# Sixteen attention heads: loops written out in full, and the output weights' scaling moved from GpSimd to ScalarE

### Which function is being tuned?

```python
D, H, P, E, K, F = (1024, 16, 64, 8, 2, 512)
q = _rope(jnp.einsum('bsd,hdp->bhsp', x, Wq))
k = _rope(jnp.einsum('bsd,hdp->bhsp', x, Wk))
gv = _gate(x, Wsel_v)
v = jnp.einsum('bsd,bhse,hedp->bhsp', x, gv, Wv)
att = jax.nn.softmax(jnp.einsum('bhsp,bhtp->bhst', q, k) / np.sqrt(P), axis=-1)
o = jnp.einsum('bhst,bhtp->bhsp', att, v)
go = _gate(x, Wsel_o)
return jnp.einsum('bhsp,bhse,hepd->bsd', o, go, Wo)
```

### What does the change do?

The loops over heads of DVE, ACT and PE become plain Python loops, so that every head is written out and `h` is a constant in each wait and address; POOL and the DMA queue keep theirs. For the output weights, the two scaling passes of each chunk go from POOL to ACT, at four places in the head's order, and POOL only subtracts. The count of the semaphore `w_split` stays at three per chunk. The projections' weights are split as before. The diff without the lines that only change their indentation:

```diff
+            def split(c):
+                return [("split", 0, KD + c)]
+
...
-            order += max_(1) + values(6)
-            order += sc(1, 0, 1) + rough(4) + values(7) + sc(1, 2, 3) + rough(5) + values(8) + max_(2) + sc(1, 4)
+            order += split(0) + max_(1) + values(6)
+            order += sc(1, 0, 1) + split(1) + rough(4) + values(7) + sc(1, 2, 3) + split(2) + rough(5) + values(8) + max_(2) + sc(1, 4) + split(3)
...
             def split_outputs(h):
 
-                pool.wait_ge(o_ready, PER_HEAD * h + LATE)
                 for c in range(KD, n_chunks):
-                    pool.wait_ge(w_in[c % 2], 16 * (n_chunks // 2 * h + c // 2 + 1))
-                    split(wo_hi[:, c - KD, :], wo_lo[:, c - KD, :], stage[:, c % 2, :], w_split,
-                          SPLIT * n_chunks * h + SPLIT * c, split_gate)
+                    pool.wait_ge(w_split, SPLIT * n_chunks * h + SPLIT * c + 2)
+                    pool.tensor_tensor(wo_lo[:, c - KD, :], stage[:, c % 2, :], wo_hi[:, c - KD, :], ALU.subtract)\
+                        .then_inc(w_split, 1)
...
-            with dve.Fori(0, H // UNROLL) as g:
-                for q in range(UNROLL):
-                    h = UNROLL * g + q
+            for h in range(H):
...
-            with act.Fori(0, H // UNROLL) as g:
-                for q in range(UNROLL):
-                    h = UNROLL * g + q
+            for h in range(H):
...
+                def high_outputs(c):
+
+                    if c == KD:
+                        act.wait_ge(o_ready, PER_HEAD * h + LATE)
+                    act.wait_ge(w_in[c % 2], 16 * ((KD + PAIRS) // 2 * h + c // 2 + 1))
+
+                    before = SPLIT * (KD + PAIRS) * h + SPLIT * c
+                    act.wait_ge(w_split, before)
+                    act.activation(wo_hi[:, c - KD, :], stage[:, c % 2, :], ACT.Copy, scale=SW).then_inc(w_split, 1)
+                    act.wait_ge(w_split, before + 1)
+                    act.activation(stage[:, c % 2, :], stage[:, c % 2, :], ACT.Copy, scale=SW).then_inc(w_split, 1)
...
+                    if what == "split":
+                        high_outputs(n)
...
-            with pe.Fori(0, H // UNROLL) as g:
-                for q in range(UNROLL):
-                    h = UNROLL * g + q
+            for h in range(H):
```

More of the change, by code:

```diff
@@ L56 @@
 CHN = CH * T
-UNROLL = 4
 Q_LO, Q_HI, MAXC, K_LO, K_HI, K_HI2, TOKW = 0, 64, 128, 132, 196, 260, 328
@@ L1040, in _ @@
             dve.sem_inc(og_pair_ready, 2 * CH)
-            with dve.Fori(0, H // UNROLL) as g:
-                for q in range(UNROLL):
-                    h = UNROLL * g + q
[L1044 to L1148, removed]
-                        if what == "weights":
-                            p_low(j, n)
-                        if what == "normalise":
-                            normalise(j)
-                        if what == "turn outputs":
-                            gated(j)
-                        if what == "output":
-                            add_out(j, n)
-                    chain.leave(0)
@@ new lines, in _, with rotate, table, values @@
+            for h in range(H):
+                def rotate(i):
+                    par = i % 2
+                    qk = qk32[:, par, :, :]
+                    half = NROT // 2
+                    def table(first, n):
+                        return rope[:, i:i + 1, first:first + n].to_broadcast([T, 2, n])
+                    dve.wait_ge(qk_pass, NT * h + i + 1)
+                    if i:
+                        dve.wait_ge(rope_ready, NT * h + i)
+                    dve.tensor_tensor(rot[:, 0, :, :], qk[:, :, 0:NROT], table(0, NROT), ALU.mult)
+                    dve.tensor_tensor(rot[:, 1, :, 0:half], qk[:, :, half:NROT], table(NROT, half), ALU.mult)
+                    chain.step(dve.tensor_tensor(rot[:, 1, :, half:NROT], qk[:, :, 0:half], table(NROT + half, half),
+                                                 ALU.mult))
+                    dve.tensor_tensor(qk32[:, par, :, 0:NROT], rot[:, 0, :, :], rot[:, 1, :, :], ALU.add)\
+                        .then_inc(rope_ready, 1)
+                def values(i):
+                    par = i % 2
+                    dve.wait_ge(values_ready, NT * h + i + 1)
+                    gate = gv[:, i:i + 1, ds(EX * h, EX)].rearrange("p o e -> p (o e)").unsqueeze(2)
+                    chain.step(dve.tensor_tensor(vprod[:, :, :], ps[0:T, values_bank(i), :].rearrange("p (e c) -> p e c", e=EX),
+                                                 gate.to_broadcast([T, EX, P]), ALU.mult))
+                    dve.tensor_reduce(v32[:, par, :], vprod[:, :, :].rearrange("p e c -> p c e"), AX_X, ALU.add)\
+                        .then_inc(v32_ready, 1)
+                def low_qk(i):
+                    par = i % 2
+                    dve.wait_ge(tok_hi, NT * h + i + 1)
+                    dve.tensor_tensor(columns(tok[:, i, :], Q_LO, K_LO, P), qk32[:, par, :, :],
+                                      columns(tok[:, i, :], Q_HI, K_HI, P), ALU.subtract).then_inc(tok_ready, 1)
+                def low_values(i):
+                    dve.wait_ge(vt_hi, NT * h + i + 1)
+                    dve.scalar_tensor_tensor(vt[:, i, 0:P], v32[:, i % 2, :], SQ / (SX * SW), vt[:, i, P:2 * P],
+                                             ALU.mult, ALU.subtract).then_inc(vt_ready, 1)
+                def take_kb(i):
+                    dve.wait_ge(qkT_ready, NT * h + i + 1)
+                    dve.tensor_copy(kb[0:P, i, 0:T], ps16[0:P, 4 + i % 2, 2 * PITCH:2 * PITCH + T]).then_inc(kb_ready, 1)
+                def row_max(i):
+                    dve.wait_ge(smax_ready, NT * h + i + 1)
+                    chain.done(dve.tensor_reduce(mx[:, 0:1], ps[0:T, 0:2, 0:4 * T], mybir.AxisListType.XY, ALU.max))
+                    chain.step(dve.tensor_reduce(mx[:, 1:2], ps[0:T, 2, 0:2 * T], AX_X, ALU.max))
+                    dve.tensor_scalar(tok[:, i, MAXC:MAXC + 1], mx[:, 0:1], mx[:, 1:2], -1.0 / SM, ALU.max, ALU.mult)\
+                        .then_inc(max_ready, 1)
+                def p_low(j, u):
+                    dve.wait_ge(exp_done, ONE + KU * NCK * h + KU * j + u + 1)
+                    dve.tensor_tensor(pT_lo[:, j % 2, 2 * u:2 * u + 2, :, 0:T], p_block(j, u),
+                                      pT_hi[:, j % 2, 2 * u:2 * u + 2, :, 0:T], ALU.subtract).then_inc(plo_ready, 1)
+                def add_out(j, n):
+                    dve.wait_ge(o_ready, output_count(h, j, n) + 1)
+                    into = acc[:, CH * j + n // 2, (n % 2) * HALF:(n % 2 + 1) * HALF]
+                    dve.scalar_tensor_tensor(into, ps[0:T, 6 + n % 2, :], 1.0 / (SQ * SW), into, ALU.mult, ALU.add)\
+                        .then_inc(acc_added, 1)
+                def normalise(j):
+                    values = ps[0:T, AV, 0:OT].rearrange("p (s c) -> p s c", s=CH)
+                    dve.wait_ge(av_ready, ONE + NCK * h + j + 1)
+                    chain.done(dve.reciprocal(rsum[:, :], values[:, :, 2 * P:2 * P + 1].rearrange("p s o -> p (s o)")))
+                    chain.step(dve.tensor_copy(o_low[:, :, :], values[:, :, 0:P]))
+                    chain.step(dve.tensor_tensor(o_sum[:, :, :], o_low[:, :, :], values[:, :, P:2 * P], ALU.add))
+                    dve.tensor_tensor(o32[:, :, :, :], o_sum[:, :, :].unsqueeze(2).to_broadcast([T, CH, 2, P]),
+                                      rsum[:, :].unsqueeze(2).unsqueeze(3).to_broadcast([T, CH, 2, P]), ALU.mult)\
+                        .then_inc(o32_ready, 1)
+                def gated(j):
+                    dve.wait_ge(ot_ready, NCK * h + j + 1)
+                    dve.wait_ge(go_in[j % 2], 32 * (((NCK + 1 - j % 2) // 2) * h + j // 2 + 1))
+                    for a in range(CH):
+                        oT = ps[:, AV, OT + a * T:OT + (a + 1) * T].unsqueeze(1).to_broadcast([128, PAIRS, T])
+                        dve.tensor_tensor(og32[:, :, a * T:(a + 1) * T], go_b[:, j % 2, :, a * T:(a + 1) * T], oT,
+                                          ALU.mult).then_inc(og_ready, 1)
+                    for a in range(CH):
+                        dve.wait_ge(og_hi_ready, CH * (NCK * h + j) + a + 1)
+                        dve.tensor_tensor(og_lo[:, j % 2, :, a, 0:T], og32[:, :, a * T:(a + 1) * T],
+                                          og_hi[:, j % 2, :, a, 0:T], ALU.subtract).then_inc(og_pair_ready, 1)
+                chain.enter(h, NT * 2 + NT * 2 + NCK * 3)
+                for what, j, n in head_order():
+                    if what == "project":
+                        if n < NT:
+                            rotate(n)
+                        if n >= 1:
+                            low_qk(n - 1)
+                    if what == "values":
+                        values(n)
+                        if n >= 1:
+                            low_values(n - 1)
+                        if n == NT - 1:
+                            low_values(n)
+                    if what == "turn":
```

(188 more changed lines are left out.)

170 lines of the change are left out of this document (removed).

### What did one profiled run look like?

One profiled execution on the slowest core, in us unless ns is written; L12 is line 12 of the kernel. 1 busy time (PEld: TensorE's weight loads), 2 busy tenths in 40 slices (PEclk: granted clock), 3 DMA queues, 4 the chain that ended last, 5 costly groups with the idle time before them and its releaser, 6 DMA issues.

```text
span 3226.7 us, 58976 instructions
## 1 busy us (share of the span) xinstructions
PE 2913.7 (90%) x20307; PEld 1657.5 (51%) x20307; DVE 2083.8 (65%) x4489; ACT 1023.9 (32%) x2243; POOL 834.3 (26%) x704
## 2 busy tenths in 40 slices
PE   2778886999999898999899999999999999989988
PEld 1434444564646454646454555555555454555544
DVE  7676575666665756575757575757575757575774
ACT  1222443232323322332323232323232323232354
POOL 6000103414040505050505050505050505050430
PEclk9888998999999999999999999999999999999999
DMA  3221126111111212121202020202020202020244
GB/s 109 75 62 56 59 69 141 45 48 47 46 49 44 59 34 59 33 63 29 69 23 73 21 72 20 72 21 72 20 72 21 72 20 79 14 79 14 85 91 120
DMA packets 94430, 182.13 MB, mean 56 GB/s; under 512 B 8450, under 2 KB 56118, under 8 KB 94012
## 3 DMA queue, kind: packets, MB, share of 16 engines
q1 hardware_dynamic: 46170, 120.90, 12.6%
q10 hardware_dynamic: 43794, 41.93, 5.5%
q0 software_dynamic: 4176, 15.49, 2.4%
HBM read 161.00 MB, written 22.40 MB: 57 GB/s over the span
## 4 chain that ended last, share of the span: by engine, by line
PE 73%; DVE 13%; issue 6%; ACT 4%; DVEq 2%; DMA 1%; ACTq 0%; POOL 0%; SPq 0%; POOLq 0%
PE ps L1658 25%; PE ps L1692 21%; PE ps L1677 7%; PE ps L1755 5%; PE ps L1740 2%; PE ps L1741 2%; PE ps L1832 2%; PE ps L1721 2%; DVE v L1071 2%; DVE h_hi L880 1%; DVEq L553 1%; ACT pT L1401 1%; PE ps L1529 1%; PE ps L1810 1%; DVE mx L1092 1%
## 5 line engine op out<-in xcount | busy, mean ns | idle before, releaser
L1658 PE MATMUL ps<-wo_hi,og_hi 128*128 128x512 f16 x1312 | 498.7, 380 | 2.6 <-DVE arena L1177 1.3
L1658 PE MATMUL ps<-wo_hi,og_lo 128*128 128x512 f16 x1312 | 498.0, 380 | 0.0
L1658 PE MATMUL ps<-wo_lo,og_hi 128*128 128x512 f16 x1312 | 497.6, 379 | 0.0
L1692 PE MATMUL ps<-wqkv_hi,xT_hi 128*128 128x512 f16 x1280 | 490.9, 384 | 0.0
L1692 PE MATMUL ps<-wqkv_lo,xT_hi 128*128 128x512 f16 x1280 | 490.6, 383 | 0.0
L1692 PE MATMUL ps<-wqkv_hi,xT_lo 128*128 128x512 f16 x1280 | 490.0, 383 | 0.0
L671 POOL TENSOR_SCALAR wo_hi<-stage 128x1024 f16<-128x1024 f32 x68 | 78.9, 1160 | 1582.7 <-PE ps L1658 1582.6
L1099 DVE TENSOR_TENSOR pT<-p,pT 125x500 f16<-125x500 f32 x400 | 358.6, 902 | 161.0 <-ACT pT L1401 159.8
L1399 ACT ACTIVATE p<-ps,consts 125x500 f32<-125x500 f32 x400 | 270.7, 677 | 364.2 <-PE ps L1741 280.5
L1069 DVE TENSOR_TENSOR vprod<-ps,gv 125x512 f32<-125x512 f32 x160 | 110.3, 690 | 424.3 <-PE ps L1692 424.2
L1383 ACT ACTIVATE vt<-v 125x64 f16<-125x64 f32 x160 | 41.0, 257 | 896.5 <-DVE v L1071 896.5
(11 more groups left out here) (266 smaller groups left out, 5371.6 us busy)
## 6 DMA issues: line engine op xcount, KB each, us to landing
stage<-wqkv SPq DMA_DIRECT2D x128, 320.0 KB, 3.0
go_b<-goT_dram ACTq DMA_DIRECT2D x160, 250.0 KB, 4.3
stage<-wo SPq DMA_DIRECT2D x64, 512.0 KB, 3.8
xb<-x SPq DMA_DIRECT2D x20, 448.0 KB
a_dram<-h_hi SPq DMA_DIRECT2D x10, 560.0 KB
h_lo<-a_dram SPq DMA_DIRECT2D x10, 560.0 KB
x_dram<-xb SPq DMA_DIRECT2D x10, 500.0 KB
x_dram<-rowvecs POOLq DMA_DIRECT2D x10, 500.0 KB, 21.7
```

What stands on the lines that cost most here:

```text
L1658: last = pe.matmul(ps[:, 6 + half, :], o_part_[:, j % 2, k, a, :], w_part[:, k, half * HALF:(half + 1) * HALF], start=(k == 0 and o_part_ ...
L1692: last = pe.matmul(ps[:, values_bank(i), :], x_part[:, k, i, :], w_part[:, k, 2 * P:WQKV], start=(k == 0 and x_part is xT_hi and w_part is ...
```

### How fast was the old version?

| what | us |
|---|---|
| median of three runs (lowest, highest) | 3220.37 (3213.52, 3228.55) |
| the profiled execution, its time | 3228.54 |
| the profiled execution, its span | 3226.7 |
| PE busy in the span | 2913.7 (90%) |
| DVE busy | 2083.8 (65%) |
| ACT busy | 1023.9 (32%) |
| POOL busy | 834.3 (26%) |
| one chunk of output weights on POOL, its three passes when undisturbed | 1.05, 1.05, 2.13 |
| mean granted TensorE clock, share of full | 0.971 |

### What happened to the run time?

| | before | changed |
|---|---|---|
| median us (lowest, highest) | 3223.34 (3213.52, 3228.55) | 3145.62 (3140.82, 3147.75) |
| span of the profiled execution | 3226.7 | 3144.1 |
| PE busy | 2913.7 | 2885.4 |
| span less PE busy | 313.0 | 258.7 |

Of the 82.6 us between the two spans 54.3 us are idle time of PE and 28.3 us are PE's own busy time, although it does the same matmuls.

A forecast was written before the change was run, and what follows sets the result against it. PE was taken to bound the heads, standing still only at a few handovers. About 35 us of row-maxima wait, 7.0 us of loop turns and 6 us of last-values wait gave 48 us: 3220 to 3172 us, range 3148 to 3198 us.

The forecast's parts named there:

- What bounds, and where: PE bounds the heads; its dearest stop, the transpose of the row maxima, waits 38.7 us for DVE; about 35 us go.
- The loop turns: PE's three waits at the turns of the loop over heads, 7.0 us in all, go.
- The wait for the last values: PE's 35.5 us wait loses an estimated 6 us; most stays, since POOL still splits the projections then.
- ACT's copies: Eight a head of about 1.06 us, 2.1 us at each place; ACT idles 5 to 7 us there, so PE is unaffected.
- The strongest case against: ACT's copies come late or wait for loads, holding back exponentials: 135 us added, less 7 us, 3348 us; slower had chance 0.05.

### Why was the prediction wrong?

**The main cause.** POOL (GpSimd) made three passes over each of the four chunks of output weights in one batch, and those passes met the subtractions of exponentials on DVE (VectorE) just ahead of the sixth row maxima of a head. Two pairs of subtractions took 2.61 and 3.58 us instead of 1.36 us, DVE was late with the maxima, and PE (TensorE), which bounds the heads, stood still 2.4 us in each of 16 heads, 38.7 us in all. The move of two of the three passes to ACT (ScalarE) at four places set POOL's remaining passes between DVE's subtractions, and the wait fell to 4.2 us. At the next stop, for the last values of the head, DVE's pass met a shorter pass of POOL, and that wait fell from 35.5 to 19.9 us. The rest of the gain is TensorE's clock, which was granted at half behind many of these stops: the heads' granted clock rose from 0.98 to 1.00, and PE's busy time fell by 28.3 us. With the move alone the kernel took 0.9747 of the time before; with POOL's passes only set apart in time and none taken from it, 0.9821; with a wait of 2.7 us a head put back into the changed kernel by DVE work alone, 0.9981.

**What bounds, and where: right.** The forecast named the transpose of the row maxima as the dearest stop of PE and POOL's timing as its reason. It expected 35 of 38.7 us to go; 34.5 us went. With POOL's passes only set apart in time the wait fell to 6.4 us, which shows that timing, and not the amount of POOL's work, made it.

**The loop turns: right in the trace, small in time.** The forecast took 7.0 us for them. The row is gone, and writing out the loops alone gave a ratio of 0.9987 (0.9975 to 0.9999), about 4 us.

**The wait for the last values: the term was too small.** The forecast gave it 6 us; it fell by 15.6 us, from 35.5 to 19.9 us. The DVE pass that PE waits for there is short, 0.21 us undisturbed, and pays for whichever POOL pass it meets. Before, in one head, it began at 1582.85 us beside POOL's subtraction of the projections' weights, and both ended at about 1584.1 us:

```profile
1582.85 1.27 DVE L1082 SCALAR_TENSOR_TENSOR vt<-v,vt 125x64 f16<-125x64 f32 x1 [0.19 <-ACT vt L1383]
...
1582.64 1.40 POOL L677 TENSOR_TENSOR wqkv_lo<-stage,wqkv_hi 128x640 f16<-128x640 f32 x1
```

In the changed kernel POOL's last subtraction of output weights, held back until ACT had made its copies, ends later relative to the values, and the pass meets the first, short pass of the projections' batch instead (DVE, then POOL):

```profile
1548.94 0.81 DVE L1081 SCALAR_TENSOR_TENSOR vt<-v,vt 125x64 f16<-125x64 f32 x2
...
1548.82 0.72 POOL L673 TENSOR_SCALAR wqkv_hi<-stage 128x640 f16<-128x640 f32 x1
```

The forecast reasoned that POOL would still be splitting the projections then, so most would stay; it did not ask which of the three passes DVE would meet.

**The clock: a term that was left out.** This is the step that put the time outside the range. The sum counted idle time only, 48 us, while PE's busy time fell by a further 28.3 us. Between 550 and 2780 us of the span 22 stretches at half clock, 78.5 us, became 3, 10.2 us; over the whole span 190.9 us at half clock became 133.8 us. The sign was in the trace before: behind a stop of 2.52 us for the row maxima matmuls started 0.42 us apart instead of 0.22 us.

The falls begin at more than one stop. In the kernel before, 7 of the 22 stretches begin at the stop for the row maxima, 14 at the stop for the last values or the stops for the outputs behind it, and one at a loop turn. For the row maxima it is shown by the changed kernel with DVE made late there, with POOL's work unchanged: a stop of 0.3 or 1.5 us brought a fall there in none of 16 heads, one of 2.7 us in 7, one of 4.3 us in all 16; the kernel before, with 2.5 us, had 7. A fall there made the next stop longer too: with the stop of 2.7 us, that for the last values took 2.23 us in the 7 heads with a fall and at most 1.25 us in the other 9. For the larger part, the falls at the last values, the evidence is weaker. With POOL's passes only set apart in time, PE's stop for the row maxima was down to 0.4 us, but that for the last values stayed at 1.95 us, and PE's busy time fell by 4.7 us only; with the move alone it was 1.25 us, and busy time fell by 26.6 us. These two kernels differ in POOL's work as well, and no run changed the stop for the last values alone, so its share of the clock is argued and not shown. Each count is of one execution.

**The sum again.** From the two traces: maxima 34.5, last values 15.6, loop turns 7.0, the transposed maxima's neighbour (rough scores waiting for the previous maximum) 6.5, clock 28.3, less 6.1 us of a longer wait for DVE's additions, is 85.8 us; the spans differ by 82.6 us. The rest is in waits that changed by under 5 us each.

**ACT's copies: right.** The strongest case against, that eight copies a head hold back the exponentials at 3348 us, did not come: they took 1.06 us each, and PE's waits for ACT's exponentials went from 9.0 to 8.2 us. The forecast said that ACT idles 5 to 7 us ahead of each batch of values; in the head shown it was 4.6 to 6.7 us, still twice what two copies take.

**What the move gives beyond the timing** is the difference between 0.9747 and 0.9821, some 24 us. In the two traces 22 us of it are PE's busy time: 5 stretches at half clock, 17.1 us, against 15, 75.1 us. In one head each, DVE's two passes over the last values took 1.40 us with the passes only set apart, where POOL's last subtraction of output weights ran into them by 0.64 us, and 0.70 us with the move, where that subtraction ended earlier. That this is the whole reason was not tried on its own.

### What carries over to other kernels?

When GpSimd does bulk work beside VectorE, look at when its passes run, not at its share of the span: here GpSimd was busy in 26% of the span, and moving two of its passes off one batch gave 2.5%, because that batch sat just ahead of a handover to the bounding engine; two added lines that spread the batch won 1.8% without moving any work. Price a short stop of TensorE in its idle time and in the matmuls behind it; where the timeline shows them at double spacing after the stop, take that into the sum. Count at which stop each fall of the clock begins: here the dearest wait had 7 of 22, and the stops after it, for the last values and the outputs, 14.

### What did the runs show of the hardware?

A VectorE pass that subtracts one SBUF operand from another and starts just after a GpSimd pass is not slowed in proportion: it stands until the GpSimd pass has ended and then runs at its own pace. Started at 1601.35 us beside a POOL pass from 1601.28 to 1603.40 us, it ended at 1603.94 us, 0.54 us behind it, where it takes 0.68 us alone. VectorE reductions of PSUM (1.19 us) and products that read PSUM (0.69 us) kept their time beside such POOL passes, and so did ACT's exponentials (0.68 us). The Trainium skill, in "SBUF — State Buffer", section "SBUF: two separate sides", calls the port pair of VectorE and GpSimd an exclusive lock that the first to start holds for its whole instruction, also against a VectorE operation with two SBUF inputs; the traces here agree, with the 2.59 us of that pass.

The price of PE's stop for the row maxima was uneven. Stops of 1.5 us brought no fall of its clock there in 16 heads and cost their own length. Stops of 2.5 to 2.7 us brought one in 5 to 7 of 16 heads, at the same length of stop in each; stops of 4.3 us brought one in every head. In the kernel with 2.7 us busy time grew by 16.8 us in one execution, in that with 4.3 us by 67.8 us, and in both the next stop, for the last values, grew as well.
